# Two mixtures of experts with the down products eight groups behind, and matmuls whose result nobody reads ahead of attention

### What is the reference?

```python
router_probs = softmax(x_flat @ router_w)
topk_probs, topk_idx = top_k(router_probs, 2)
coeff = einsum('tk,tke->te', topk_probs, one_hot(topk_idx, 16))
for g, u, d, c in experts:
    acc = acc + (silu(x_flat @ g) * (x_flat @ u)) @ d * c[:, None]
out = acc + silu(x @ shared_gate_w) * (x @ shared_up_w) @ shared_down_w
# attention after it, 16 heads of 8
attn = softmax(SCALE * einsum('binc,bjnc->bnij', q, k)); out = einsum('bnij,bjnc->binc', attn, v)
```

### What does the change do?

In both mixtures the down product of step k is issued after the gate and up products of step k+8 (`LAG`), and `it` has 10 buffers where it had 3. VectorE's step is split: `product(k)` reads PSUM at once, `mix(k)` multiplies with the coefficients seven steps later. The router works on unit 0 alone first, then on unit 1, then on units 2 and 3; the turns of units 1 to 3 and all logits lie between the gate and up products. The semaphores of `cb` count pairs of groups, not halves. GpSimd normalises units 1 to 3, VectorE only unit 0. The opening matmuls of a mixture are 3 of 512 columns, where they were 10 of 128. After the last down product of the first mixture TensorE runs 4 products of 512 columns that nobody reads, 2 more at the start of attention, and one of 256 columns in each of the first 7 slots.

```diff
@@ -1408,14 +1408,18 @@
     PGate, PUp, PX, PAcc, PM = bank[0:2], bank[2:4], bank[4], bank[5:7], bank[7]
     G, R = mo.groups, mo.routed
     ORDER = (R, *range(R))
-    BUFS, WARM = 3, 10
-    HALF = CHUNKS // 2
-    BATCHES = (slice(0, HALF), slice(HALF, CHUNKS))
+    N = UNITS * G
+    LAG, WARM = 8, 3
+    BUFS = LAG + 2
+    BATCHES = ((0,), (1,), (2, 3))
+    TURN_AT, LOGITS_AT = {1: 2, 2: 4, 3: 6}, (1, 6, 11)
+    chunks = lambda k: slice(BATCHES[k][0] * UC, (BATCHES[k][-1] + 1) * UC)
+    ORDER_M = [(kind, x) for k, units in enumerate(BATCHES) for kind, x in (("L", k), *(("C", u) for u in units))]
     s_var, s_rstd, s_xn, s_mod, s_lg, s_ex, s_oh, s_cT, s_mix, s_down, s_chain = (
         sem(n) for n in "var rstd xn mod lg ex oh cT mix down chain".split())
     xt_w, xt_r, pm_w, pm_r, acc_r = (sem(n) for n in "xt_w xt_r pm_w pm_r acc_r".split())
     gate_w, gate_r, up_w, up_r = (sem(n) for n in "gate_w gate_r up_w up_r".split())
-    s_cb = [[sem(f"cb{p}_{h}") for h in range(2)] for p in range(2)]
+    s_cb = [[sem(f"cb{p}_{h}") for h in range(R // 2)] for p in range(2)]
...
@@ -1452,7 +1456,7 @@
                 for i in range(mo.per):
                     sp.dma_start(cb[u % 2][i * mo.f:(i + 1) * mo.f, j, :],
                                  rows[u, mo.per * j + i, :].partition_broadcast(mo.f)
-                                 ).then_inc(s_cb[u % 2][2 * j // R], 16)
+                                 ).then_inc(s_cb[u % 2][j // 2], 16)
...
@@ -1471,11 +1475,11 @@
 
     @block.gpsimd
     def _(g):
-        for k, own in enumerate(BATCHES):
+        for k, own in enumerate((slice(0, UC), slice(UC, CHUNKS))):
             g.wait_ge(s_var, k + 1)
             nc.gpsimd.tensor_tensor(rstd[:, own], var[:, own], shared.mhalf[:, own], ALU.pow).then_inc(s_rstd, 1)
         g.wait_ge(s_rstd, 2)
-        for c in range(HALF, CHUNKS):
+        for c in range(UC, CHUNKS):
             ins = nc.gpsimd.tensor_scalar(xn[:, c, :], shared.x_tok[:, c, :], bna[:, c, 0:1], rstd[:, c:c + 1],
                                           ALU.subtract, ALU.mult)
             if c % UC == UC - 1:
...
 
-        def logits(u):
-
-            pe.wait_ge(xt_r, u + 1)
-            if u % 2 == 0:
-                need(pe, pm_r, TURN_M["L", u // 2])
-            for c in range(UC):
-                k = u % 2 * UC + c
-                ins = pe.matmul(PM[:, k * EXPERTS:(k + 1) * EXPERTS], hT[:, u, c * P:(c + 1) * P],
-                                mo.router[:], start=True, stop=True)
-            if u % 2 == 1:
-                ins.then_inc(pm_w, 1)
+        def logits(k):
+
+            need(pe, pm_r, TURN_M["L", k])
+            for u in BATCHES[k]:
+                pe.wait_ge(xt_r, u + 1)
+                for c in range(UC):
+                    i = (u - BATCHES[k][0]) * UC + c
+                    ins = pe.matmul(PM[:, i * EXPERTS:(i + 1) * EXPERTS], hT[:, u, c * P:(c + 1) * P],
+                                    mo.router[:], start=True, stop=True)
+            ins.then_inc(pm_w, 1)
 
         def coefficients(u):
 
-            pe.wait_ge(s_oh, u // 2 + 1)
+            pe.wait_ge(s_oh, next(k for k, units in enumerate(BATCHES) if u in units) + 1)
             need(pe, pm_r, TURN_M["C", u])
             for c in range(UC):
...
             for bk, w, r, wt_ in ((PGate[b], gate_w, gate_r, mo.gate), (PUp[b], up_w, up_r, mo.up)):
@@ -1535,33 +1536,32 @@
             ins.then_inc(s_down, 1)
 
         for k in range(WARM):
-            pe.matmul(PAcc[k % 2][:, 0:P], shared.ident[:], shared.ident[:], start=True, stop=True)
+            pe.matmul(PAcc[k % 2][:], shared.ident[:], shared.x_tok[:, 0:UC, :], start=True, stop=True)
         turned(0)
-        turned(1)
-        logits(0)
-        logits(1)
-        gate_up(0)
-        gate_up(1)
-        for k in range(UNITS * G):
-            if k == 0:
-                coefficients(0)
-            elif k in (1, 2):
-                turned(k + 1)
-            if k >= 1:
-                down(k - 1)
-                gate_up(k + 1)
-            if k == 1:
-                coefficients(1)
-            elif k in (3, 4):
-                logits(k - 1)
-            elif k in (8, 9):
-                coefficients(k - 6)
+        for k in range(N + LAG):
+            if k < N:
+                gate_up(k)
+            if k >= LAG:
+                down(k - LAG)
+            for u in range(1, UNITS):
+                if k == TURN_AT[u]:
+                    turned(u)
+            for b, units in enumerate(BATCHES):
+                at = k - LOGITS_AT[b]
+                if at == 0:
+                    logits(b)
+                if 0 <= at - 4 < len(units):
+                    coefficients(units[at - 4])
             i = k - (UNITS - 1) * G
-            if i >= 0 and pr is not None:
+            if 0 <= i < G and pr is not None:
                 if i == 0:
                     pe.wait_ge(pm_r, len(TURN_M))
                 pr.start_tensor(pe, PM, i)
-        down(UNITS * G - 1)
+        if pr is not None:
+            pe.wait_ge(gate_r, N)
+            for k in range(4):
+                pe.matmul(PGate[0][:], shared.ident[:], shared.bc[5][:].rearrange("p b d -> p (b d)")[:, 0:UNIT],
+                          start=True, stop=True)
 
...
@@ -1596,18 +1596,17 @@
             nc.scalar.activation(sg[b][:], PGate[b][:], ACT.Silu).then_inc(gate_r, 1)
 
         shifted(0)
-        shifted(1)
-        exponentials(0)
-        for k in range(UNITS * G):
+        for k in range(N):
             silu(k)
-            if k < 2:
-                turned_coefficients(k)
-            if k in (1, 2):
-                shifted(k + 1)
-            elif k == 6:
-                exponentials(1)
-            elif k in (8, 9):
-                turned_coefficients(k - 6)
+            for u in range(1, UNITS):
+                if k == TURN_AT[u]:
+                    shifted(u)
+            for b, units in enumerate(BATCHES):
+                at = k - LOGITS_AT[b]
+                if at == 1:
+                    exponentials(b)
+                if 0 <= at - 4 < len(units):
+                    turned_coefficients(units[at - 4])
             i = k - (UNITS - 1) * G
             if i >= 0 and pr is not None:
                 pr.start_scalar(act, PM, i)
...
 
-        def mix(k):
-
-            u, g, b, t = k // G, ORDER[k % G], k % 2, it[k % BUFS]
+        def product(k):
+
+            b, t = k % 2, it[k % BUFS]
             v.wait_ge(up_w, k + 1)
             v.wait_ge(gate_r, k + 1)
             need(v, s_down, k - BUFS + 1)
             V.tensor_tensor(t[:], sg[b][:], PUp[b][:], ALU.mult).then_inc(up_r, 1)
+
+        def mix(k):
+
+            u, g, t = k // G, ORDER[k % G], it[k % BUFS]
             v.wait_ge(up_r, k + 1)
             if g == R:
+                need(v, s_mix, k)
                 v.sem_inc(s_mix, 1)
             else:
-                v.wait_ge(s_cb[u % 2][2 * g // R], 16 * mo.per * R // 2 * (u // 2 + 1))
+                v.wait_ge(s_cb[u % 2][g // 2], 32 * mo.per * (u // 2 + 1))
                 V.tensor_tensor(t[:], t[:], cb[u % 2][:, g, :], ALU.mult).then_inc(s_mix, 1)
 
...
 
-        stats(BATCHES[0])
+        stats(slice(0, UC))
         V.tensor_scalar(shift[:, 0, :], mo.mod[:, 4, :], 1.0, None, ALU.add)
         V.tensor_scalar(shift[:, 1, :], mo.mod[:, 3, :], 0.0, None, ALU.add).then_inc(s_mod, 1)
         v.wait_ge(s_rstd, 1)
-        for c in range(HALF):
+        for c in range(UC):
             ins = V.tensor_scalar(xn[:, c, :], shared.x_tok[:, c, :], bna[:, c, 0:1], rstd[:, c:c + 1],
                                   ALU.subtract, ALU.mult)
-            if c % UC == UC - 1:
-                ins.then_inc(s_xn, 1)
-        stats(BATCHES[1])
+        ins.then_inc(s_xn, 1)
+        stats(slice(UC, CHUNKS))
         v.wait_ge(shared.s_w2, 16 * shared.late)
-        route(0)
-        places(0)
-        weights(0)
-        for k in range(UNITS * G):
-            mix(k)
-            u, i = k // G, k % G
-            if i == 0 and u >= 1:
-                add(u - 1)
-            if k == 4:
-                route(1)
-            elif k == 5:
-                places(1)
-            elif k == 6:
-                weights(1)
-            if u == UNITS - 1 and pr is not None:
+        for k in range(N + LAG):
+            if k < N:
+                product(k)
+            if k >= LAG - 1 and k - LAG + 1 < N:
+                mix(k - LAG + 1)
+            done = k - LAG
+            if done >= G and done % G == 0:
+                add(done // G - 1)
+            for b, units in enumerate(BATCHES):
+                at = k - LOGITS_AT[b]
+                if at == 0:
+                    route(b)
+                elif at == 1:
+                    places(b)
+                elif at == 2:
+                    weights(b)
+            i = k - (UNITS - 1) * G
+            if 0 <= i < G and pr is not None:
                 pr.start_vector(v, PM, i)
         add(UNITS - 1)
...
@@ -2045,8 +2051,17 @@
             else:
```

(15 more changed lines are left out.)

### What does the profiler show before the change?

How to read it: one execution, slowest core, us unless ns; L and a number is a source line. 1 busy time by engine, 2 the same in 40 slices (tenths; PEclk the granted TensorE clock), 3 DMA queues, 4 the chain that set the end, 5 groups by cost and what they waited for, 6 DMA issues and landing times. The chain is left out here.

```text
span 876.7 us, 15814 instructions
## 1 busy us (share of the span) xinstructions
PE 719.4 (82%) x5477; PEld 451.7 (52%) x5477; DVE 607.1 (69%) x1504; ACT 482.8 (55%) x953; POOL 317.5 (36%) x407
## 2 busy tenths in 40 slices
PE   3277699898988988999745599997889898878887
PEld 3245355555555555555425356654455555545555
DVE  1666888899998989889984355665566666634455
ACT  2166788888888888887631222221455665543321
POOL 2527565555665555555553600024303020004000
PEclk8589999999999999999985799998799999997899
DMA  5301020000010000000000233300000000000222
GB/s 134 147 2 27 7 47 17 6 2 3 17 30 8 2 3 3 2 1 2 3 1 0 90 107 100 96 1 1 0 3 1 1 2 1 1 2 21 79 64 85
DMA packets 33337, 24.56 MB, mean 28 GB/s; under 512 B 17469, under 2 KB 25178, under 8 KB 33258
## 3 DMA queue, kind: packets, MB, share of 16 engines
q1 hardware_dynamic: 30746, 22.75, 9.1%
q10 hardware_dynamic: 2512, 0.79, 0.4%
HBM read 19.73 MB, written 1.31 MB: 24 GB/s over the span
## 5 line engine op out<-in xcount | busy, mean ns | idle before, releaser
L601 PE MATMUL bank<-hnT,wi_all 128*128 128x512 f32 x192 | 119.5, 709 | 20.4 <-DVE cv L1186 9.0
L2128 DVE TENSOR_REDUCE mx<-bank 128x2 f32<-128x512 f32 x128 | 83.8, 687 | 56.7 <-PE bank L1988 56.7
L1186 DVE SCALAR_TENSOR_TENSOR cv<-bank,par,cv 128x510 f32<-128x510 f32 x144 | 107.1, 744 | 15.5 <-ACT cv L908 11.9
L1216 DVE SCALAR_TENSOR_TENSOR eb<-eb,Gs 128x512 f32<-128x512 f32 x128 | 99.1, 796 | 7.3 <-POOL Gs L420 4.5
L2081 ACT ACTIVATE Pt<-bank 128x512 f32<-128x512 f32 x128 | 69.5, 595 | 52.6 <-PE bank L2002 52.5
L1988 PE MATMUL bank<-km,q 32*128 32x256 f32 x512 | 77.6, 420 | 21.0 <-ACT Pt L2081 14.0
L1596 ACT ACTIVATE f_sg<-bank 128x512 f32<-128x512 f32 x56 | 33.5, 598 | 103.1 <-PE bank L1524 99.8
L993 ACT ACTIVATE eb<-bank 128x512 f32<-128x512 f32 x128 | 74.6, 598 | 18.3 <-PE bank L722 17.0
L1533 PEld LDWEIGHTS bank<-moe_down,f_it 128*128 128x128 f32 x448 | 58.9, 198 | 40.5 <-DVE f_it L1688 24.6
L1682 DVE TENSOR_TENSOR f_it<-f_sg,bank 128x512 f32<-128x512 f32 x56 | 38.4, 685 | 59.3 <-PE bank L1524 47.8
L453 POOL TENSOR_TENSOR cv<-cv,prod 128x255 f32<-128x255 f32 (+2 forms) x96 | 73.9, 789 | 8.1 <-ACT cv L908 5.5
(11 more groups left out here) (238 smaller groups left out, 1467.0 us busy)
## 6 DMA issues: line engine op xcount, KB each, us to landing
f_cb<-f_rows SPq DMA_DIRECT2D x64, 128.0 KB, 3.0
f_cb<-f_rows SPq DMA_DIRECT2D x64, 64.0 KB, 2.1
cdiag<-negsel SPq DMA_DIRECT2D x8, 256.0 KB, 2.5
cdiag<-cTs SPq DMA_DIRECT2D x128, 3.0 KB
wi_all<-in_W_in SPq DMA_DIRECT2D x1, 1164.0 KB, 9.9
x_tok<-in_x SPq DMA_DIRECT2D x4, 256.0 KB, 14.6
out_x<-x_tok SPq DMA_DIRECT2D x4, 256.0 KB, 2.4
wo_all<-in_W_out SPq DMA_DIRECT2D x1, 512.0 KB, 7.9
```

Of the source, the lines that this page charges most:

```text
L601: pe.matmul(bk[:], wi_all[:, layer(m), off:off + P], hnT[m % 2][:], start=True, stop=True).then_inc(w, 1)
L1186: ins = V.scalar_tensor_tensor(acc[:, :, s:], src[:, :, :SEQ - s], par[:, layer(m), j:j + 1], acc[:, :, s:], ALU.mult, ALU.add)
L1216: V.scalar_tensor_tensor(e[:], e[:], 1.0, Gs[n % 2][:, i // 2, None, :].to_broadcast([P, 4, CHUNK]), ALU.min, ALU.mult).then_inc(s_M, 1)
L2128: V.tensor_reduce(mx[s][:, :, col], PN[H % NB][:].rearrange("p (c t) -> p c t", c=2), AX.X, ALU.max).then_inc(n_r[H % NB], 1)
```

### What were the times without the change?

| | |
|---|---|
| time, median of 3 (us) | 876.62 |
| the profiled execution's own time (us) | 878.47 |
| its span (us) | 876.7 |
| TensorE busy | 719.4 us, 82% |
| VectorE busy | 607.1 us, 69% |
| ScalarE busy | 482.8 us, 55% |
| GpSimd busy | 317.5 us, 36% |
| first mixture, first to last down product (us from the start) | 489.3 to about 603.3 |
| second mixture, first to last down product | 805.1 to 872.6 |

### What was expected?

TensorE was taken to bound the middle of both mixtures, with the loss at their start, in idle time and half clock. Sum: 876.6 - 9 - 8 - 4 = 855.6 us, said as 857 us, range 848 to 867 us.

### Faster or slower?

The kernel now needs 1.6% less time.

The changed kernel takes 862.78 us (861.5 to 863.56, 4 runs) against 876.18 us (875.63 to 880.42), a ratio of 0.984 with a 95% interval of 0.981 to 0.987: 13.4 us faster, above the 857 us forecast and inside its range. The profiled executions took 878.47 us before and 862.32 us after.

The account below looks back on a forecast made before the run.

Parts of the forecast that it names:

- The main cause: Start of both mixtures: late coefficients make TensorE wait 6.53 and 3.49 us, then run at half clock for some 5 us.
- The first mixture, said to gain 9 us: First mixture: 6.5 us idle, 2 smaller waits, 2.5 half clock, 2 earlier gate products, less 3.5; 9 us in all.
- smaller waits: First mixture: idle time that goes besides the 6.5 us of idle, about 2 us.
- earlier start: Both mixtures: 2 us each; in the first, gate products start before the turn and logits of unit 1.
- the charge for the router: First mixture: about 3.5 us lost to VectorE's routing and one more pair of table loads among the early steps.
- Attention, said to gain 4 us: Attention: unread products hold the clock, six slots each 1 us shorter, about 2 us cost at the boundary; 4 us gained.
- The second mixture, said to gain 8 us: Second mixture: 12 us gained in all, less some 4 us as closing down products wait for the last unit's coefficients; 8 us.
- The way it might have ended slower: Half clock in attention, unread products cost 18 us, coefficients' waits move to mixtures' ends: 880 us; slower by over 0.5%: 0.05.

### Why was the prediction right in direction and range, and 6 us too low?

The forecast was 857 us, in a range of 848 to 867 us; the changed kernel takes 862.78 us, where the kernel before takes 876.18 us.

**The main cause, as forecast.** Both kernels send the router's coefficients through HBM, and VectorE can't finish a routed group (one that is multiplied with them) before they return. Before the change TensorE stood still for it, 6.53 us in the first mixture and 3.49 us in the second, and then worked at half clock. With the down products eight groups behind it works through gate and up products of later groups in that time; the waits are 0.41 and 1.07 us. That this is what made the kernel faster is shown by taking the cause away: when unit 0's coefficients are a tile that is already there, the kernel before falls from 877.65 to 864.08 us, 13.6 us less and about what the change gains, and the changed kernel with the same edit takes 865.16 us, no faster. The distance has to be long enough: with the same order of router and turns and the down products five groups behind, the kernel took 889.28 us. What that order, and the finer semaphores of the coefficients, bring with the old distance was not run.

**The first mixture, said to gain 9 us.** It gained 10.6 us (130.25 to 119.67 us). About 6.5 us are idle time, 6.1 us of it the one long wait, and 4.1 us busy time, most of it the half clock. The step held and was sized a little low. Its terms (6.5 us of idle, 2 us of smaller waits, 2.5 us of half clock, 2 us of earlier start, less 3.5 us for the router's work) make 9.5 us and were written down as 9. The smaller waits and the charge for the router can't be told apart in the traces: of idle time beyond the long wait only 0.3 us went.

**The earlier start and the opening.** I counted 2 us in each mixture for the gate products starting ahead of unit 1's turn. They start sooner: 9.68 us after the first opening product before and 7.25 us after in the first mixture, 9.99 us (788.05 to 798.04 us) and 6.18 us in the second. But that the opening is now three wide products has no part in it: with ten narrow ones the changed kernel takes 861.41 us.

**Attention, said to gain 4 us.** Net it gained 2.5 us: the first six slots are 5.3 us shorter at full clock, and the unread products put 2.8 us in front of the first scores. Without those products the kernel takes 865.04 us, its boundary is 3.41 us again and its first six slots take 19.57 us. I had about 6 and 2 us; the mechanism was right.

**The second mixture, said to gain 8 us: the term that was mis-sized.** It gained 4.7 us (88.65 to 83.93 us). The forecast had its closing down products wait some 4 us for the last unit's coefficients. That wait came and was 3.58 us, and two things that were left out came on top. Behind it the clock stood at half, and the last 32 instructions took 6.52 us where the 32 before them took 4.04 us:

```profile
849.00:853.00 4.00, 3.02 (x13) 2.81 (x14) 2.79 (x6) 0.00 (x0) 0.00 (x0) 0.50 0.62 178
```

Ahead of it stood a wait of 1.43 us for a group of the unit before. The nine closing products took 16.75 us instead of the 8 us or so that nine at 0.89 us make. With the router of this mixture asked one and two steps sooner they take 9.64 us, and the kernel 857.43 us. I had counted half clock behind the waits that the change removes and not behind the one that it makes.

**The sum.** By the forecast's own terms 21 us (9 + 8 + 4), which gives 855.6 us, said as 857 us; by the two traces 17.8 us (10.6 + 2.5 + 4.7), less 1.1 us in layers that the change doesn't touch and 0.6 us in the rest of attention. The medians differ by 13.4 us, 2.7 us less than the spans of the two profiled executions: the one before took 878.47 us, 2.3 us above its median. So 3.2 us of what is missing lie in the forecast's terms, and 4.4 us in layers and a scatter that it had no term for. That the first mixture came out 1.6 us better and attention 1.5 us worse than said, and so cancel, is luck.

**The way it might have ended slower** (half clock through attention's first slots with the unread products on the path, and the waits moved to the mixtures' ends) happened in its last part only: the clock stood at 1.00 in those slots, against 0.56 before, and one wait moved to the end of the second mixture. The cost that I gave the unread products there, 18 us, is 19 us by its own rates (six at 2 us and seven at 1 us).

### What carries over to other kernels?

When an engine waits at the start of a stage for a small result on a long way (here a transpose, a copy, a DMA to HBM and 16 DMAs back), let it work ahead on whatever does not need that result, and size the buffers by the length of the trip: eight groups covered it here, five did not. Then look at the last use of the same trip: work that ran ahead leaves only the short, dependent part for the end, and a request that used to be early enough becomes the new wait. Look at the queue that it is made from, too: here the last request stood 8.0 us in it behind the one before (833.44 to 841.44 us). Price every wait that is left with the half clock behind it.

### What did the runs show of the hardware?

**The clock.** In these traces it falls behind a wait and stays low well into the work: with the unread products left out, the scores of slot 0 ran at full clock (1.13 us) 3.41 us after the last down product, those of slot 1 at half (2.08 us), and in the kernel before the first six slots, 19.52 us, had 0.56 granted, though TensorE worked through most of them. With six unread products of 512 columns at the boundary and one of 256 columns in each slot, the same six slots took 14.23 us at 1.00. The Trainium skill ("TensorE: Matmul & The Clock Gate", section "HAM oscillation — how this bites in real kernels") describes a loop in which each wait for a DMA throttles TensorE again, so that the next products start cold; the trace agrees, with gate pairs of 1.92 us behind the 6.53 us wait and 1.02 us without it.

**VectorE held up by GpSimd.** Timeline of the kernel before with unit 0's coefficients in place, while GpSimd multiplies two tiles of 1024 columns:

```profile
498.04 2.35 POOL L1806 TENSOR_TENSOR wg<-wproj,bc 128x1024 f32<-128x1024 f32 x1
...
498.47 2.46 DVE L1694 TENSOR_TENSOR f_it<-f_it,f_cb 128x512 f32<-128x512 f32 x1
500.35 2.81 POOL L1807 TENSOR_TENSOR gb<-bp,bc 128x1024 f32<-128x1024 f32 x1
500.86 0.68 DVE L1685 TENSOR_TENSOR f_it<-f_sg,bank 128x512 f32<-128x512 f32 x1
501.57 2.13 DVE L1694 TENSOR_TENSOR f_it<-f_it,f_cb 128x512 f32<-128x512 f32 x1
...
506.89 0.69 DVE L1694 TENSOR_TENSOR f_it<-f_it,f_cb 128x512 f32<-128x512 f32 x1
```

The product of two SBUF tiles takes 2.46 and 2.13 us instead of 0.69 us; the one that has PSUM as an input takes 0.68 us in the same stretch. The Trainium skill ("SBUF — State Buffer", section "SBUF: two separate sides") says that a VectorE operation with two SBUF inputs and a GpSimd operation that reads SBUF lock a shared pair of ports against each other for a whole instruction. The trace agrees: both long products end 0.54 us after the GpSimd instruction that they met (500.93 against 500.39 us, 503.70 against 503.16 us), as if they had run only then.
